# A 16-head attention kernel whose last stage takes three of four chunks early, spreads its second attention, and adds a bias on VectorE

### Which function is being tuned?

```python
xn = _layernorm(x)                      # x: 2048 x 128
x = x + _L1_attn_ref(xn, ...) + _L1_ffn_ref(xn, ...)
# _L1_attn_ref, last line
    return PXAV @ out_w.T + out_b
# _L1_ffn_ref
    gf = _global_net(x.mean(axis=1, keepdims=True), ...)     # gate, three small layers
    out = x
    for _ in range(3):
        tf = sigmoid(gelu(gelu(gelu(out @ w1 + b1) @ w2 + b2) @ w3 + b3) @ w4 + b4)   # 128 -> 128 -> 64 -> 32 -> 1
        combined = 0.7 * gf + 0.3 * tf
        coupling = 0.1 + adaptive_range * (combined - 0.5) * 2.0
        out = out + coupling * _twist(out)                   # _twist swaps halves of the features, with signs
```

### What was edited?

The first three chunks are normalised, transposed and copied while the last chunk's values, turn and out run, and their first-layer products follow right behind the last "out". Only chunk 3 waits for the last sum. The attention goes out of the places before layers 3 and 4; in cycles 2 and 3 a half of each chunk's attention stands behind each first-layer product. The bias is no product any more: `RW` holds it on all partitions, and VectorE adds it to `ACC` in cycle 2. The separate scaling of `TW` is gone; the scale is put into the product with `TH`. Two of the last cycle's `S0` products stand before the last `TH` products instead of inside the cycle. The banks are dealt out anew.

```diff
@@ -64,6 +64,7 @@
 ROPES = 2 * NCH
 TURN_LAG, OUT_LAG = 2, 4
 SLOTS = 2 * UNITS
+FIRST_TRANSPOSES = SLOTS - 1 + TURN_LAG
 START = 5
 ROPE_SLOTS = tuple(5 * k // 2 for k in range(ROPES))
 CHUNK_MAXED = {max(p for p, (t, _, _) in enumerate(PIECES) if t // 4 == c): c for c in range(NCH)}
@@ -172,7 +173,7 @@
         GGL = sb("GGL", [P, PAIRS * D], BF16)
         MA = sb("MA", [P, mats.shape[1]])
         CO = sb("CO", [P, cols.shape[1]])
-        RW = sb("RW", [1, rows.shape[1]])
+        RW = sb("RW", [P, D])
         QS = sb("QS", [P, 2, S], F16)
         QM = sb("QM", [HD + 1, 2, S], F16)
@@ -236,7 +237,10 @@
         GG_BANKS = (ST[:, 0, :], ST[:, 1, :])
         ZT_BANKS = (ST[:, 0, :], ST[:, 1, :], RS, ST[:, 2, :])
         FFN_BANKS = (OU, RS, OU, RS)
-        NB = (WK[:, 0, :], WK[:, 1, :], OU, RS)
+        TURN_BANK, OUT_BANK = (n % WORK_BANKS for *_, n in in_order(LAST)[-2:])
+        SPARE_BANK = WORK_BANKS - TURN_BANK - OUT_BANK
+        E4 = (ST[:, 0, :], ST[:, 1, :], ST[:, 2, :], WK[:, TURN_BANK, :])
+        NB = (OU, RS, WK[:, SPARE_BANK, :], WK[:, OUT_BANK, :])
         PH = PR[:, :, :, :].bitcast(BF16).rearrange("p b j (n two) -> p b j n two", two=2)[:, :, :, :, 1]
         def mat(n, rows_=P, cols_=D):
@@ -597,6 +600,70 @@
                     mm = pe.matmul(o, OTL[:, c % 2, ts], GGH[:, at], start=False, stop=True, skip_group_check=True)
                 mm.then_inc(out_ready, 1)
+            def layer_1(n):
+                c, cs = n % NCH, slice(n % NCH * CH, (n % NCH + 1) * CH)
+                if n < NCH:
+                    pe.wait_ge(x1t_copied, n + 1)
+                    pe.wait_ge(*((normed, H * NCH - 1), (normed, H * NCH), (acc_ready, PAIRS * NCH + NCH - 1),
+                                 (acc_ready, PAIRS * NCH + NCH))[c])
+                else:
+                    pe.wait_ge(cn_out, n - NCH + 1)
+                pe.matmul(NB[c], mat(CW1), (XNT if n < NCH else COS)[:, cs], start=True, stop=True).then_inc(layer1, 1)
+            def layer_2(cyc, p):
+                pe.wait_ge(h1_ready, cyc * NCH + 2 * p + 2)
+                for j in range(2):
+                    mm = pe.matmul(NB[2 * p][64 * j:64 * j + 64, :], mat(CW2, P, 64), H1[:, 2 * p + j, :],
+                                   start=True, stop=True, skip_group_check=True)
+                mm.then_inc(layer2, 1)
+            def layer_3(cyc):
+                pe.wait_ge(h2_ready, 2 * cyc + 2)
+                for c in range(NCH):
+                    rows_ = slice(64 * (c % 2), 64 * (c % 2) + 64)
+                    mm = pe.matmul(NB[1][32 * c:32 * c + 32, :], MA[rows_, CW3 * D:CW3 * D + 32], H2[rows_, c // 2, :],
+                                   start=True, stop=True, skip_group_check=True)
+                mm.then_inc(layer3, 1)
+            def layer_4(cyc, c):
+                pe.wait_ge(h3_ready, cyc + 1)
+                rows_ = slice(32 * c, 32 * c + 32)
+                pe.matmul(NB[c], MA[rows_, CW4 * D:(CW4 + 1) * D], H3[rows_, :], start=True, stop=True)\
+                    .then_inc(layer4, 1)
+            def attention(c, half):
+                for t in (2 * half, 2 * half + 1):
+                    pe.matmul(E4[c][:, t * P:(t + 1) * P], XNT[:, (4 * c + t) * P:(4 * c + t + 1) * P], M1[:, 0, :],
+                              start=t == 0, stop=False, skip_group_check=True)
+            def plus(part, c, ready):
+                pe.wait_ge(ready, (CYCLES - 1) * NCH + c + 1)
+                for t in range(4):
+                    mm = pe.matmul(E4[c][:, t * P:(t + 1) * P], part[:, c, t * P:(t + 1) * P], mat(IDENT),
+                                   start=False, stop=part is TH, skip_group_check=True)
+                return mm
+            def transposed(c):
+                pe.wait_ge(x1n, 4 * c + 4)
+                pe.wait_ge(probs_ready, 2 * H * UNITS)
+                tile_T(lambda t: XN[:, t, :], c, x1t, E4[c])
+            def ends(w):
+                if w == FIRST_TRANSPOSES:
+                    transposed(0)
+                    transposed(1)
+                if w == SLOTS + OUT_LAG - 1:
+                    transposed(2)
+                    layer_1(0)
+                    layer_1(1)
+                    layer_1(2)
             def pair(i, slots, more, before=None):
                 units = i * SLOTS
                 used = list(before or [])
@@ -649,6 +716,8 @@
                         values(w, i * (2 * NCH) + e * NCH + c, units + w)
                     for use in last:
                         work(*use)
+                    if not more:
+                        ends(w)
             pe.wait_ge(const_ready, 1)
@@ -704,106 +773,37 @@
             pair(PAIRS - 1, LAST, False)
-            pe.wait_ge(normed, H * NCH)
-            pe.wait_ge(probs_ready, 2 * H * UNITS)
             pe.wait_ge(acc_ready, PAIRS * NCH + NCH)
...
-            def attention(c):
-                for t in range(4):
-                    o = B4[c][:, t * P:(t + 1) * P]
-                    pe.matmul(o, XNT[:, (4 * c + t) * P:(4 * c + t + 1) * P], M1[:, 0, :], start=t == 0, stop=False,
-                              skip_group_check=True)
-                    pe.matmul(o, RW[:, D:2 * D], RW[:, 0:D], start=False, stop=False, skip_group_check=True)
...
-            transposed(0)
-            transposed(1)
-            layer_1(0)
-            transposed(2)
-            layer_1(1)
             transposed(3)
-            layer_1(2)
             layer_1(3)
             for cyc in range(CYCLES):
                 if cyc:
                     for c in range(NCH):
                         layer_1(cyc * NCH + c)
+                        attention(c, cyc - 1)
                 layer_2(cyc, 0)
                 if cyc == 0:
                     pe.wait_ge(gc_done, 1)
-                    pe.matmul(B4[0][0:64, 0:1], mat(GW1, P, 64), TC[:, 4:5], start=True, stop=True)\
-                        .then_inc(gc_mm, 1)
+                    pe.matmul(E4[3][0:64, 0:1], mat(GW1, P, 64), TC[:, 4:5], start=True, stop=True).then_inc(gc_mm, 1)
                 layer_2(cyc, 1)
                 if cyc == 0:
                     pe.wait_ge(gc_act, 1)
-                    pe.matmul(B4[0][0:32, 0:1], mat(GW2, 64, 32), TC[0:64, 5:6], start=True, stop=True)\
-                        .then_inc(gc_mm, 1)
-                elif cyc == 1:
-                    attention(1)
-                else:
+                    pe.matmul(E4[3][0:32, 0:1], mat(GW2, 64, 32), TC[0:64, 5:6], start=True, stop=True).then_inc(gc_mm, 1)
+                if cyc == CYCLES - 1:
                     plus(S0, 0, s0_ready)
-                    plus(S0, 1, s0_ready)
                 layer_3(cyc)
                 if cyc == 0:
-                    attention(3)
                     pe.wait_ge(gc_act, 2)
-                    pe.matmul(B4[0][:, 0:1], mat(GW3, 32, P), TC[0:32, 6:7], start=True, stop=True)\
-                        .then_inc(gc_mm, 1)
-                    pe.wait_ge(gc_act, 3)
-                if cyc < 2:
-                    attention(2 * cyc)
-                else:
-                    plus(S0, 2, s0_ready)
-                    plus(S0, 3, s0_ready)
+                    pe.matmul(E4[3][:, 0:1], mat(GW3, 32, P), TC[0:32, 6:7], start=True, stop=True).then_inc(gc_mm, 1)
+                if cyc == CYCLES - 1:
+                    plus(S0, 1, s0_ready)
                 for c in range(NCH):
                     layer_4(cyc, c)
+                if cyc == 0:
+                    pe.wait_ge(gc_act, 3)
+            plus(S0, 2, s0_ready)
+            plus(S0, 3, s0_ready)
             for c in range(NCH):
                 plus(TH, c, cn_out).then_inc(y_ready, 1)
@@ -1056,16 +1056,40 @@
                     last = v.bn_aggr(MV[:, t, :], ST6[:, t, :])
                 last.then_inc(x1_stats, 1)
+            def reciprocals(a, b):
+                v.wait_ge(x1_std, 1 if b < NT else 2)
+                link(v.reciprocal(RD[:, a:b], SD[:, a:b]))
+            def normalised(c):
+                for t in range(4 * c, 4 * c + 4):
+                    v.tensor_scalar(XN[:, t, :], ACC[:, t, :], MV[:, t, 0:1], RD[:, t:t + 1],
+                                    ALU.subtract, ALU.mult).then_inc(x1n, 1)
+            def token_sum(c):
+                v.wait_ge(x1t_copied, c + 1)
+                return v.tensor_reduce(TC[:, 12 + c:13 + c], XNT[:, c * CH:(c + 1) * CH], AX.X, ALU.add)
             def pair(i, slots, more):
                 for w, (first, second, last) in slots.items():
                     e, u = divmod(w - 1, UNITS)
                     if u in CHUNK_END and w > 0 and (w - 1 < SLOTS or more):
                         norm(CHUNK_END[u], e, i * (2 * NCH) + e * NCH + CHUNK_END[u], i * SLOTS + w)
+                    if not more and w == SLOTS:
+                        normalised(1)
                     works(first, i)
                     works(second, i)
                     works(last, i)
+                    if not more and w == SLOTS - 1:
+                        reciprocals(0, 12)
```

(78 more changed lines are left out.)

### Where does the old version spend its time?

One profiled execution on the slowest core, in us unless ns is written; L12 is line 12 of the kernel. 1 busy time (PEld: TensorE's weight loads), 2 busy tenths in 40 slices (PEclk: granted clock), 3 DMA queues, 4 the chain that ended last, 5 costly groups with the idle time before them and its releaser, 6 DMA issues.

```text
span 889.5 us, 24783 instructions
## 1 busy us (share of the span) xinstructions
PE 803.1 (90%) x10252; PEld 532.4 (60%) x10252; DVE 674.2 (76%) x1359; ACT 486.9 (55%) x848; POOL 664.6 (75%) x716
## 2 busy tenths in 40 slices
PE   2653799999999999999999999999999999996977
PEld 1231466766676667666766676667666676665534
DVE  6758788778877887788778877888788868664455
ACT  6340366655665566555655665566556656564343
POOL 1257389988998899889888988899889988885000
PEclk9865999999999999999999999999999999997788
DMA  9250002130113012301220122012200211000223
GB/s 246 70 125 0 1 3 51 24 73 2 39 36 73 2 27 48 73 3 25 50 64 10 26 50 55 20 26 49 52 22 15 60 32 43 3 2 1 48 52 91
DMA packets 19091, 37.65 MB, mean 42 GB/s; under 512 B 5410, under 2 KB 10531, under 8 KB 18723
## 3 DMA queue, kind: packets, MB, share of 16 engines
q1 hardware_dynamic: 18978, 36.07, 17.3%
HBM read 6.63 MB, written 1.05 MB: 9 GB/s over the span
## 4 chain that ended last, share of the span: by engine, by line
PE 73%; DVE 18%; issue 3%; DMA 2%; POOL 2%; ACT 1%; SPq 1%; POOLq 0%; DVEq 0%; ACTq 0%
PE WK L528 11%; PE ST L556 11%; PE ST L555 10%; DVE MP L976 7%; PE OO L573 6%; PE OO L575 6%; PE OO L577 6%; DMA SIN<-sinT 2%; DVE WK L1016 2%; DVE XN L1019 2%; PE WK L585 2%; POOL PL L1349 2%; PE WK L540 1%; PE WK L515 1%; PE WK L517 1%
## 5 line engine op out<-in xcount | busy, mean ns | idle before, releaser
L1349 POOL TENSOR_TENSOR PL<-PR 128x512 f16<-128x512 f32 (+3 forms) x640 | 564.7, 913 | 103.0 <-ACT PR L1215 101.2
L1215 ACT ACTIVATE PR<-ST,SC 128x512 f32<-128x512 f32 (+3 forms) x640 | 376.2, 621 | 215.3 <-PE ST L556 136.8
L976 DVE TENSOR_REDUCE MP<-WK 128x1 f32<-128x512 f32 (+3 forms) x640 | 372.8, 606 | 98.3 <-PE WK L528 81.7
L573 PE MATMUL OO<-LS,PR 128*128 128x65 f16 x2176 | 231.1, 192 | 0.9 <-POOL PL L1349 0.7
L575 PE MATMUL OO<-LS,PR 128*128 128x64 f16 x2176 | 230.6, 193 | 0.0
L577 PE MATMUL OO<-LS,PL 128*128 128x65 f16 x2176 | 230.0, 192 | 0.0
L528 PE MATMUL WK<-KK,QS 128*128 128x512 f16 (+3 forms) x640 | 223.6, 352 | 4.7 <-DVE XN L1019 2.3
L556 PE MATMUL ST<-QM,KL 65*128 65x512 f16 (+3 forms) x640 | 223.6, 350 | 0.0
L555 PE MATMUL ST<-QS,KK 128*128 128x512 f16 (+3 forms) x640 | 222.1, 347 | 0.0
L573 PEld LDWEIGHTS OO<-LS,PR 128*128 128x128 bf16 x2176 | 201.8, 97 | 28.6 <-POOL PL L1349 1.3
L575 PEld LDWEIGHTS OO<-LS,PR 128*128 128x128 bf16 x2176 | 200.3, 97 | 23.2 <-issue 0.3
(11 more groups left out here) (235 smaller groups left out, 865.3 us busy)
## 6 DMA issues: line engine op xcount, KB each, us to landing
QS<-SG SPq DMA_DIRECT2D x64, 128.0 KB, 2.4
KK<-SG SPq DMA_DIRECT2D x64, 128.0 KB, 2.3
QM<-SG SPq DMA_DIRECT2D x32, 128.0 KB, 2.3
KL<-SG SPq DMA_DIRECT2D x32, 128.0 KB, 2.3
SG<-COS SPq DMA_DIRECT2D x16, 128.0 KB, 2.3
X<-x SPq DMA_DIRECT2D x4, 256.0 KB, 3.7
COS<-cosT SPq DMA_DIRECT2D x1, 1024.0 KB, 13.8
SIN<-sinT SPq DMA_DIRECT2D x1, 1024.0 KB, 19.4
```

The source lines that it names most:

```text
L573: pe.matmul(o, PH[:, b, j, ts], LS[:, k0 + j, 0:L + 1], start=(k0 + j + t == 0), stop=False, skip_group_check=True)
L976: v.tensor_reduce(MP[:, t, k // CH:k // CH + 1], WK[:, bank_of(n), 0:w], AX.X, ALU.max)\
L1215: act.activation(PR[:, g % PBUF, j, n0:CH], ST[:, scores_bank(g - LAG, j), n0:CH], ACT.Exp, scale=SC[:, 0:1]).then_inc(probs_ready, 1)
L1349: pool.tensor_tensor(PL[:, b, j, n0:CH], PR[:, b, j, n0:CH], PH[:, b, j, n0:CH], ALU.subtract)\
```

### What were the times without the change?

| | before |
|---|---|
| time, median of 3 (range) | 891.95 us (891.59 to 893.77) |
| the profiled execution: its time, its span | 891.3 us, 889.5 us |
| last chunk's output added into `ACC` (L1008) | 817.96 us |
| third-layer gelu of cycle 1 ends (834.16 + 0.69) | 834.85 us |
| first fourth-layer product of cycle 1, of cycle 2 (L741) | 843.17 us, 862.12 us |
| last gelu on `H2` in cycle 2 ends; third-layer gelu ends | 855.68 us; 860.02 us |
| granted clock, 810 to 820, 820 to 830, 840 to 850 us | 0.67, 0.65, 0.50 |
| granted clock, 850 to 860, 870 to 880 us | 0.96, 0.93 |
| TensorE busy in the whole span | 803.1 us (90%) |

### Did it help?

Faster: a run takes 1.8% less time than it did.

| | before | changed |
|---|---|---|
| time, median (range), 4 runs each | 892.86 us (891.59 to 894.01) | 876.85 us (875.96 to 877.95) |
| ratio, 95% interval | | 0.9822 (0.9801 to 0.9842) |
| profiled execution, its span | 889.5 us | 874.2 us |

The change makes the kernel 1.8% faster, by 16.0 us. The runs further down show that it got there in another way than the forecast says. (The 891.95 us further up is the median of three of these four executions of the kernel before.)

The account below looks back on a forecast made before the run. The tail after the last attention head was taken as one thread, bound by how soon engines hand tiles on. 4 + 8 + 2 - 1 = 13 us less, about half a microsecond back for clock: 879.5 us, range 875.5 to 885.

Parts of the forecast that it names:

- without attention in the way the fourth layer starts at once: Cycle 1: without attention and its bias products on TensorE, VectorE's first product comes near 834.5 instead of 846.49; 8 us.
- halves between first-layer products, 2 us net gain in cycle 2: Cycle 2: attention halves cost about 0.8 us each at full clock, against 1.33 us between chunks; 2 us net gain.
- third cycle, 1 us lost: Cycle 3: halves cancel the moved S0 products' gain; two S0 products before the last sums, 0.98 us each; 1 us lost.
- front, 4 us: After the last sum only chunk 3's work remains; first gelus end near 826.9 instead of 831.1 us; 4 us won.
- strongest counter-argument: Early transposes and normalisations delay the last chunk's chain, halves run at half clock, all 13 us eaten, ending at 895.
- colder clock, half a microsecond: In a tail with more gaps, a colder clock gives back about half a microsecond.
- Bias additions on VectorE: Four additions of about 0.7 us fit VectorE's idle 8.15 us.

### Why the prediction came out right, and what was wrong in it

**The main cause of the outcome is the bias, taken off TensorE.** The forecast added up 4 us for early chunks, 8 us for attention out of the way in cycle 1, 2 us in cycle 2, and 1 us lost in cycle 3, less half a microsecond for a colder clock: 12.5 us. The measured 16.0 us and the stretches look like it, but the reason given for the largest term was wrong, and that the sum came out close is luck in part. With the bias alone moved to VectorE, in an otherwise unchanged kernel, the time fell by 11.5 us to 880.22 (of the 11.2 us between the profiled spans, 8.6 lie in cycles 1 and 2, where the bias products stood). With attention put back in its old places, the changed kernel itself got 5.0 us faster, 871.9 us. With the bias products put back as well it took 888.44: 16.5 us more. Taken in this order the change is made of 4 to 5 us for everything else (early chunks above all), 16.5 us for the bias, and 5.0 us lost by spreading the attention. The price of the bias depends on what stands around it, and on the clock: 11.5 us in the kernel before, 16.5 us with attention in its old places and all else changed, 24.6 us in the spread halves.

**Step "without attention in the way the fourth layer starts at once", 8 us: right size, wrong cause.** From the end of cycle 1's third-layer gelu (H3 ready) to VectorE's first product of that cycle (`TH` times `TW`) it took 11.6 us before and 4.0 after. The fourth layer did start at once, at 828.81 us with H3 ready at 828.76. But with nothing changed except the bias it took 6.3 us, and with attention in its two old places and all else changed 4.7 us: each block of a chunk is then 1.1 us at full clock. The forecast counted a block as attention "with its bias products" and took the place for the fault. So of the 7.7 us the bias gives 5.4 and the place only 0.8. The 1.5 us between go with the separate scaling of `TW`, which the forecast had at nothing: it stood between VectorE's updates, where with it 4.4 us pass and without it 2.7. No run undoes the scaling alone.

**Why they cost so much.** They are 1x128 products that alternate with 128-row ones. First, the switch: at full clock a pair of passes takes 0.42 us where rows alternate and 0.22 us where a bias product with all 128 rows stands in its place. So the eight pairs of a chunk's block take 3.3 us, against 1.1 us for the block of attention alone. In the run with one-row products the weight load isn't begun beneath the product before. The Trainium skill, in "TensorE: Matmul & The Clock Gate", section "Part 3: Packing small matmuls — row/col tiling", says that a weight load overlaps running matmuls only when its row group differs, and in another place of that section it also lets a load into a background weight buffer go ahead. By the first sentence alone the trace disagrees: loads for the same 128 rows began 0.21 us ahead of their product, and those that went from 128 rows to one and back didn't.

Second, the clock. With one-row products in the halves it stayed at 0.50 for 12 us in which TensorE counted as busy throughout, and with them in the old places it fell from 1.00 to 0.50 in unbroken work. With 128-row bias products in the halves it was at 0.98 in the same place. Switch and clock together are 901.44 against 879.41 us. The Trainium skill says on the same page, in the section "Part 1: The HAM clock gate", that activity releases the throttle; in the 12 us above the trace doesn't show that. Nor does the clock always stay down: in cycle 2 of the kernel before, it was 1.00 throughout two blocks with one-row products, from 854.87 to 862.6 us. What about these products holds the clock down stays open, since the run with 128 rows changed the rows and took away the gaps between weight loads at once.

**Step "halves between first-layer products, 2 us net gain in cycle 2": the net was right, its parts weren't.** Cycle 2 did take 2.0 us less (17.8 to 15.8). Without the spreading it takes 14.0 us: bias and the rest gave 3.8 us and the halves took 1.8 back. A half was put at 0.8 us at full clock; it took 0.44 us there, but 0.85 and 0.57 us behind the first two first-layer products, which ran at half clock after TensorE's wait for VectorE. In that stretch the first-layer products already hold the pace, and the halves delay what every later layer waits for.

**Step "third cycle, 1 us lost".** Measured: 0.4 us lost with the tail (16.6 to 16.8 and 4.6 to 4.9). With attention out of cycle 3 it took 13.8 us, so the halves cost 3.0 us there, and the rest of the change gave 2.8 back: the moved `S0` products, the scaling of `TW` and the clock have a part in it, but no run tells them apart. The two products before the last sums hardly cost: the tail grew by 0.2 us, not by 0.98 us for each. They begin at 864.50 us, while VectorE still waits for the tanh.

**Step "front, 4 us": mis-sized, and balanced by the next stretch.** The first gelus came 5.6 us sooner behind the last sum. TensorE was thought to be at half clock there; it was granted 1.00 up to 820 us. Then 1.3 us went back, because the clock dropped at 822 us, in the layer-2 products. Undoing the early chunks alone cost 4.3 us.

The last sum itself came 1.8 us earlier. Of that 1.2 us were there at chunk 2's addition into `ACC` already (806.95 and 805.72 us), ahead of every instruction that was moved, and in the other kernels this same point lies between 805.6 and 808.0 us without a clear tie to the edit. The other 0.6 us go with the clock: the last chunk's transposes and output products ran at full instead of half clock. The forecast's strongest counter-argument, that the early work delays the last chunk's chain, was worth little: from chunk 2's addition to the last one it took 10.45 us, against 10.14 us with late chunks and nearly the same clock, in the run that moved only the bias.

**Step "colder clock, half a microsecond".** It went the other way. The mean granted clock went up, from 0.953 to 0.966; with attention in the old places it was 0.952 with the bias products and 0.968 without.

**Bias additions on VectorE** take 2.49 us in a wait of cycle 2 and leave 4.0 us idle: free, as forecast.

### What carries over to other kernels?

A product of one row (here a bias) wasn't cheap among fp32 products of 128 rows: it cost the switch both ways, and the clock was often low around it. Add such a term on an engine that waits (2.49 us of VectorE here), or give the product all rows: the second alone was worth 22 us here. And before moving work out of the path, price the work without its small companions: when a block shrinks to 1.1 us in a place where its engine mostly waits, that place can be better than a gap in a stretch where the same engine sets the pace. Here the kernel without the spreading was 5.0 us faster than the change as made. A change of several parts that comes out as forecast proves none of the parts; the four combinations of two parts, places and bias, told them apart.

### What did the runs show of the hardware that was not expected?

- Alternating one-row and 128-row fp32 products with 128 columns: 0.42 us for two passes of either kind at full clock, 0.72 us at half; with 128 rows throughout 0.22 and 0.43 us.
- The granted clock fell from 1.00 to 0.50 between 852 and 856 us in a stretch where TensorE counted as busy for all of every 4 us, with one-row products among the work. In another kernel such products ran from 854.87 to 862.6 us at 1.00 throughout.
- The clock at one and the same place differs from run to run: at the last chunk's transposes, before which TensorE's work is the same in all kernels, they took 1.09 us in some profiles and 0.63 us in others.
